# Score bound of the slots' attention as a second product into the score bank, with query norms summed for all heads in the query stage

## The diff under test

Scores now stay in their bank. A second product adds minus the bound to the bank that holds the scores: a matrix `ck` that is zero but for one row (minus the largest key norm of the head, times 1.02), times `sq`, whose row h holds the norms of the queries of head h. ScalarE takes the exponential straight from the bank; VectorE's subtraction and its buffer `sb` are gone, and the score bank is freed by the exponential. The squared queries are made by VectorE in the query stage and summed there by TensorE for all heads into one bank for each range, with a selector that puts head h in row h; their square roots are made once at the head of the attention stage. The QN pieces leave the attention stage. VectorE, not ScalarE, copies the FV products out of their bank. `ck` is made by VectorE once a head, from a square root that ScalarE makes of the largest key norm.

```diff
@@ plan_ffn, prep
             rest = [("KN", h, ch) for ch in range(max(nk - 2, 0), nk)]
-            rest += [("QN", h, r) for r in range(self.NR)]
@@ pe_q
                 i.then_inc(s["fq"], c.up("fq", n))
+                if n >= 2:
+                    self.pe_qnorm(pe, n - 2)
+        for n in range(H * r.NR - 2, H * r.NR):
+            self.pe_qnorm(pe, n)
+
+    def pe_qnorm(self, pe, n):
+        r, b, s, c = self.r, self.b, self.s, self.c
+        h, k = divmod(n, r.NR)
+        cw = r.ranges[k][3]
+        if n == 0:
+            pe.wait_ge(s["pz"], c.at("pz", ("q", r.NR - 1)))
+        pe.wait_ge(s["q2"], c.at("q2", n))
+        pe.matmul(self.width(b.ps[2 + k][:, 0:cw], k), b.cb[:, B_SEL + 15 - h:B_SEL + 143 - h],
+                  self.width(b.q2[n % 2][:, 0:cw], k), start=(h == 0), stop=(h == H - 1)
+                  ).then_inc(s["qn"], c.up("qn", n))
+    def dve_q(self, dve):
+        r, b, s, c = self.r, self.b, self.s, self.c
+
+        dve.wait_ge(s["scp"], c.at("scp", 4 * r.OT - 1))
+        for k in range(r.NR):
+            dve.memset(b.ps[2 + k][:], 1.0).then_inc(s["pz"], c.up("pz", ("q", k)))
+        for n in range(H * r.NR):
+            h, k = divmod(n, r.NR)
+            _, _, c0, cw = r.ranges[k]
+            q = b.q[:, h, c0:c0 + cw]
+            dve.wait_ge(s["qe"], c.at("qe", n))
+            if n >= 2:
+                dve.wait_ge(s["qn"], c.at("qn", n - 2))
+            dve.tensor_tensor(b.q2[n % 2][:, 0:cw], q, q, op=ALU.mult).then_inc(s["q2"], c.up("q2", n))
@@ pe_tile
+                pe.wait_ge(s["sqn"], c.at("sqn", ("q", r.NR - 1)))
+                pe.wait_ge(s["ck"], c.at("ck", h))
             if ti >= 2:
-                pe.wait_ge(s["sub"], c.at("sub", ti - 2))
-            pe.matmul(self.width(b.ps[2 + ti % 2][:, 0:cw], k), b.fk[h % 2][:, j * P:(j + 1) * P],
-                      self.width(b.q[:, h, c0:c0 + cw], k), start=True,
+                pe.wait_ge(s["ex"], c.at("ex", ti - 2))
+            sc = self.width(b.ps[2 + ti % 2][:, 0:cw], k)
+            pe.matmul(sc, b.fk[h % 2][:, j * P:(j + 1) * P], self.width(b.q[:, h, c0:c0 + cw], k),
+                      start=True, stop=False)
+
+            pe.matmul(sc, b.ck[h % 2][:], self.width(b.sq[:, c0:c0 + cw], k), start=False,
                       stop=True).then_inc(s["fs"], c.up("fs", ti))
@@ act_s4, once ahead of the pieces
+        act.wait_ge(s["qn"], c.at("qn", H * r.NR - 1))
+        for k, (_, _, c0, cw) in enumerate(r.ranges):
+            ln = b.rd[k % 2][:, 0:cw]
...
+            act.activation(ln, b.ps[2 + k][:, 0:cw], AF.Ln, bias=b.cf[:, F_TINY:F_TINY + 1]
+                           ).then_inc(s["act"], c.up("act", ("qn", k)))
+            act.wait_ge(s["act"], c.at("act", ("qn", k)))
+            act.activation(b.sq[:, c0:c0 + cw], ln, AF.Exp, scale=0.5
+                           ).then_inc(s["sqn"], c.up("sqn", ("q", k)))
@@ act_s4, pieces (the squares, logarithms and exponentials of QN and the copy of FV are removed)
+            elif x[0] == "KN" and x[2] == nk - 1:
+
+                h = x[1]
+                km, sk = b.kma[:, h % 2:h % 2 + 1], b.skm[:, h % 2:h % 2 + 1]
+                act.wait_ge(s["kma"], c.at("kma", h))
...
+                act.activation(sk, km, AF.Ln, bias=b.cf[:, F_TINY:F_TINY + 1]
+                               ).then_inc(s["act"], c.up("act", ("km", h)))
+                act.wait_ge(s["act"], c.at("act", ("km", h)))
+                act.activation(sk, sk, AF.Exp, bias=b.cf[:, F_SLACK:F_SLACK + 1], scale=0.5
+                               ).then_inc(s["skm"], c.up("skm", h))
@@ act_tile
-            act.wait_ge(s["sub"], c.at("sub", ti))
+            act.wait_ge(s["fs"], c.at("fs", ti))
...
-            act.activation(b.pb[ti % 6][:, 0:cw], b.sb[ti % 3][:, 0:cw], AF.Exp
+            act.activation(b.pb[ti % 6][:, 0:cw], b.ps[2 + ti % 2][:, 0:cw], AF.Exp
@@ dve_s4
+                    dve.wait_ge(s["skm"], c.at("skm", h))
+                    if h >= 2:
+                        dve.wait_ge(s["fs"], c.at("fs", (h - 1) * r.TL - 1))
+                    dve.tensor_scalar(b.ck[h % 2][:], b.cb[:, B_ONE:B_ONE + P],
+                                      b.skm[:, h % 2:h % 2 + 1],
+                                      b.cf[:, F_NEYE + h:F_NEYE + h + 1], op0=ALU.mult,
+                                      op1=ALU.mult).then_inc(s["ck"], c.up("ck", h))
+            else:
+                g, t = x[1], x[2]
+                dve.wait_ge(s["fp"], c.at("fp", m))
+                if g >= 2 and t == 0:
+                    dve.wait_ge(s["fa"], c.at("fa", 4 * (g - 1) * r.TL - 1))
+                dve.tensor_copy(b.vg[g % 2][:, t, :], ps[:]).then_inc(s["fve"], c.up("fve", m))
@@ dve_tile
-            dve.wait_ge(s["fs"], c.at("fs", ti))
-            dve.wait_ge(s["c"], c.at("c", r.fidx[("QN", h, k)]))
-            if ti >= 3:
-                dve.wait_ge(s["ex"], c.at("ex", ti - 3))
-            dve.tensor_tensor(b.sb[ti % 3][:, 0:cw], b.ps[2 + ti % 2][:, 0:cw],
-                              b.c[h % 2][:, c0:c0 + cw], op=ALU.subtract
-                              ).then_inc(s["sub"], c.up("sub", ti))
```

More of the change, by code:

```diff
@@ L30 @@
 U_F1, U_F2, U_WD, U_N = 160, 224, 288, 289
-F_VEC, F_IOTA, F_EYE, F_ONE, F_KCOL, F_B, F_EPS, F_EPS1, F_TINY, F_N = \
-    0, 96, 608, 736, 864, 880, 881, 882, 883, 884
+F_VEC, F_IOTA, F_EYE, F_ONE, F_KCOL, F_B, F_EPS, F_EPS1, F_TINY, F_SLACK, F_NEYE, F_N = \
+    0, 96, 608, 736, 864, 880, 881, 882, 883, 884, 885, 901
 GNW, GNB, LN1S, LN1B, LN2S, LN2B = range(6)
 B_EYE, B_MASK, B_TRI, B_ONE, B_MEAN, B_MEANC, B_A1, B_A0, B_C6, B_N = \
-    0, 128, 512, 640, 768, 896, 1024, 1152, 1280, 1344
+    0, 128, 512, 640, 768, 896, 1024, 1152, 1312, 1376
+B_SEL = B_A0 + 17
 def chunks(total, w=512):
@@ L380, in __init__ @@
         self.kma = m.new("kma", [P, 2], F32)
+        self.skm = m.new("skm", [P, 2], F32)
         self.ring = [m.new(f"ring{i}", [P, C], BF16) for i in range(8)]
@@ L470, in __init__ @@
         self.fk = [m.new(f"fk{i}", [P, TK], BF16) for i in range(2)]
-        self.c = [m.new(f"c{i}", [P, OWN], F32) for i in range(2)]
+        self.sq = m.new("sq", [P, OWN], BF16)
+        self.ck = [m.new(f"ck{i}", [P, P], BF16) for i in range(2)]
         assert m.top <= z2
@@ L475, in __init__ @@
         self.k2 = [m.new(f"k2{i}", [P, 512], BF16) for i in range(2)]
-        self.q2 = [m.new(f"q2{i}", [P, W], BF16) for i in range(2)]
         self.rd = [m.new(f"rd{i}", [P, W], F32) for i in range(2)]
@@ L482, in __init__ @@
         self.pb = [m.new(f"pb{i}", [P, W], BF16) for i in range(6)]
-        self.sb = [m.new(f"sb{i}", [P, W], F32) for i in range(3)]
+        m.top = z3d
+        self.q2 = [m.new(f"q2{i}", [P, W], BF16) for i in range(2)]
         m.top = x0
@@ L1475, in pe_s4 @@
                             self.pe_tile(pe, ti, ones)
-            elif kind == "KN":
+            else:
                 h, ch = x[1], x[2]
@@ L1480, in pe_s4 @@
                 pe.matmul(ps[:, 0:cw], ones, b.k2[(h * nk + ch) % 2][:, 0:cw], start=True,
[L1481 to L1486, removed]
                           stop=True).then_inc(s["fp"], c.up("fp", m))
@@ L1507, in ffreed @@
             return [("fve", m)]
-        if x[0] == "KN":
-            return [("kmx", m)]
-        return [("act", ("c1", m))]
+        return [("kmx", m)]
     def pe_tile(self, pe, ti, ones):
@@ L1574, in act_s4 @@
         self.rows_landed(act)
+        act.wait_ge(s["qn"], c.at("qn", H * r.NR - 1))
+        for k, (_, _, c0, cw) in enumerate(r.ranges):
+            ln = b.rd[k % 2][:, 0:cw]
+            if k >= 2:
+                act.wait_ge(s["sqn"], c.at("sqn", ("q", k - 2)))
+            act.activation(ln, b.ps[2 + k][:, 0:cw], AF.Ln, bias=b.cf[:, F_TINY:F_TINY + 1]
[3 more added lines that the diff above has]
+                           ).then_inc(s["sqn"], c.up("sqn", ("q", k)))
+        act.wait_ge(s["sqn"], c.at("sqn", ("q", r.NR - 1)))
         for what, x in self.ffn_steps():
@@ L1579, in act_s4 @@
             m = r.fidx[x]
-            ps = b.ps[m % 2]
             if what == "begin":
[L1583 to L1591, removed]
                 continue
-            if x[0] != "FK":
-                act.wait_ge(s["fp"], c.at("fp", m))
             if x[0] == "FK":
@@ L1603, in act_s4 @@
                                ).then_inc(s["k2"], c.up("k2", m))
[L1604 to L1611, removed]
-                if h >= 2:
[L1613 to L1619, removed]
+            elif x[0] == "KN" and x[2] == nk - 1:
+                h = x[1]
+                km, sk = b.kma[:, h % 2:h % 2 + 1], b.skm[:, h % 2:h % 2 + 1]
+                act.wait_ge(s["kma"], c.at("kma", h))
+                if h >= 2:
+                    act.wait_ge(s["ck"], c.at("ck", h - 2))
+                act.activation(sk, km, AF.Ln, bias=b.cf[:, F_TINY:F_TINY + 1]
[3 more added lines that the diff above has]
+                               ).then_inc(s["skm"], c.up("skm", h))
     def act_tile(self, act, ti):
@@ L1651, in dve_s4 @@
```

(21 more changed lines are left out.)

## The program it belongs to

```python
def transformer_layer(x, ...):
    xn = layer_norm(x, ln1_scale, ln1_bias)
    q = (xn @ wq.T).reshape(B, S, H, DH)          # H = 16 heads, DH = 128
    k = (xn @ wk.T).reshape(B, S, H, DH)
    v = (xn @ wv.T).reshape(B, S, H, DH)
    scores = jnp.einsum('bqhd,bkhd->bhqk', q, k) / np.sqrt(DH)
    scores = jnp.where(causal, scores, -1e9)
    attn = jax.nn.softmax(scores, axis=-1)
    ctx = jnp.einsum('bhqk,bkhd->bqhd', attn, v).reshape(B, S, D)
    x = x + ctx @ wo.T
    xn2 = layer_norm(x, ln2_scale, ln2_bias)
    return x + gelu(xn2 @ w_ff1.T) @ w_ff2.T
...
output = jnp.where(d == 0, out0, jnp.where(d == 1, out1, out2))   # d: route of the token
...
x = x + s * silu(output)                                          # x: (4, 2048, 2048)
```

## Where the time went without the edit

| What | us |
|---|---|
| Time, median of 3 runs (lowest to highest) | 2458.21 (2422.05 to 2582.75) |
| The profiled execution's own time | 2432.39 |
| Its span, core 0 (the slowest; even role) | 2430.6 |
| Span of core 1 (odd role) | 2393.2 |
| Spans of all 8 cores | 2378.7 to 2430.6 |
| Core 0, 1100 to 1700 us (600 us of the attention stage): PE busy | 395.01 |
| the same: VectorE (DVE) busy | 341.46 |
| the same: ScalarE (ACT) busy | 337.67 |

### Profiler output for the unedited kernel

How to read it: one execution, slowest core, us unless ns; L and a number is a source line. 1 busy time by engine, 2 the same in 40 slices (tenths; PEclk the granted TensorE clock), 3 DMA queues, 4 the chain that set the end, 5 groups by cost and what they waited for, 6 DMA issues and landing times. The chain is left out here.

```text
span 2430.6 us, 38505 instructions; the slowest of 8 cores (2378.7 to 2430.6 us)
## 1 busy us (share of the span) xinstructions
PE 1854.1 (76%) x15142; PEld 1222.3 (50%) x15270; DVE 1222.1 (50%) x2290; ACT 909.5 (37%) x1744; POOL 273.9 (11%) x409
## 2 busy tenths in 40 slices
PE   3699999998899778987666767665937999995342
PEld 1344555555465223743333333332827999994231
DVE  3497777776532655215554645566581412314232
ACT  2300233334322544434555555566765032142010
POOL 0000000000111000100000000000101111113653
PEclk8899999999999998999888888986968999997565
DMA  9475443442236588933121020110816999997842
GB/s 258 181 179 131 117 107 94 113 115 46 55 79 196 136 203 194 182 53 70 18 44 18 9 52 9 30 36 14 190 37 115 172 170 169 168 167 129 120 94 69
DMA packets 82574, 263.66 MB, mean 108 GB/s; under 512 B 11806, under 2 KB 22046, under 8 KB 76882
## 3 DMA queue, kind: packets, MB, share of 16 engines
q0 software_dynamic: 49120, 168.00, 39.9%
q1 hardware_dynamic: 33268, 93.10, 11.9%
HBM read 374.37 MB, written 36.70 MB: 169 GB/s over the span
## 5 line engine op out<-in xcount | busy, mean ns | idle before, releaser
L871 PE MATMUL ps<-a_xn,a_ring 128*128 128x512 bf16 (+1 forms) x2255 | 434.9, 346 | 7.0 <-ACT a_sg L1025 3.0
L1944 POOL DMA_DIRECT2D a_ring<-wu x273 | 145.5, 538 | 2013.5 <-PE ps L871 421.0
L871 PEld LDWEIGHTS ps<-a_xn,a_ring 128*128 128x128 bf16 x2304 | 225.1, 98 | 181.0 <-issue 8.3
L1911 DVE TENSOR_TENSOR a_x<-ps,a_x 128x384 f32<-128x384 f32 (+1 forms) x192 | 115.1, 602 | 374.6 <-PE ps L1856 287.9
L1696 DVE TENSOR_TENSOR a_sb<-ps,a_c 128x384 f32<-128x384 f32 (+1 forms) x336 | 188.1, 578 | 220.1 <-PE ps L1525 219.7
L1856 PE MATMUL ps<-a_h,a_ring 128*128 128x0 bf16 x3072 | 231.9, 239 | 69.7 <-issue 69.7
L1856 PEld LDWEIGHTS ps<-a_h,a_ring 128*128 128x128 bf16 x3072 | 219.7, 102 | 81.1 <-issue 80.9
L1856 PE MATMUL ps<-a_x2n,a_ring 128*128 128x0 bf16 x3072 | 215.8, 233 | 49.6 <-ACT a_x2n L1779 30.8
L1629 ACT ACTIVATE a_pb<-a_sb 128x384 bf16<-128x384 f32 (+1 forms) x336 | 176.9, 541 | 202.2 <-DVE a_sb L1696 170.3
L1856 PEld LDWEIGHTS ps<-a_x2n,a_ring 128*128 128x128 bf16 x3072 | 209.4, 99 | 55.6 <-ACT a_x2n L1779 30.0
L1468 PE MATMUL ps<-a_ring,a_xn 128*128 128x512 bf16 x618 | 180.6, 425 | 41.2 <-DVE a_fk L1672 18.2
(11 more groups left out here) (190 smaller groups left out, 2596.5 us busy)
## 6 DMA issues: line engine op xcount, KB each, us to landing
a_ring<-wu POOLq DMA_DIRECT2D x273, 512.0 KB, 7.5
a_xb<-x_all SPq DMA_DIRECT2D x20, 1024.0 KB, 6.4
a_tab<-tabf SPq DMA_DIRECT2D x16, 1280.0 KB, 8.1
a_xp<-x_all SPq DMA_DIRECT2D x40, 256.0 KB, 5.6
out_own<-a_yo SPq DMA_DIRECT2D x40, 256.0 KB, 5.0
xn_rows<-a_xt SPq DMA_DIRECT2D x10, 512.0 KB, 2.9
xs_rows<-a_xs SPq DMA_DIRECT2D x4, 1280.0 KB, 11.3
a_xnp<-xn_rows SPq DMA_DIRECT2D x40, 128.0 KB, 4.7
```

The source lines that it names most:

```text
L871: i = pe.matmul(ps[:, 0:cw], wt[:, ct * P:(ct + 1) * P], b.xn[:, ct, r.L * P + c0:r.L * P + c0 + cw], start=(ct == 0), stop=(ct == CT - 1))
L1911: dve.tensor_tensor(x2, b.ps[n % 6][:, 0:cw], x2, op=ALU.add).then_inc(s["f2e"], c.up("f2e", n))
L1944: pool.dma_start(out=b.ring[slot][:], in_=d["wu"][src]).then_inc(s[w], c.up(w, key, 16))
```

## Expected

TensorE, busiest in attention yet idle about a third, waits on the engines carrying tiles and bounds. Ended waits less added products and chain save 84 us (core 0), 24 us (core 1): 2370 us, 8 in 10 between 2325 and 2420.

## On the chip

The edit saved 6.1% of the run time.

The changed kernel takes 2292.37 us (median, 2275.31 to 2314.18) against 2441.08 us (2422.05 to 2582.75) for the kernel before, timed together; the ratio is 0.9392 (95% interval 0.9227 to 0.9557), 6.1% faster. In some executions the cores of one die have a lower granted clock and the time is longer (2314.18 us of the changed kernel is one); the ratio compares the others. The forecast was 2370 us with a range of 2325 to 2420. Its slowest core is core 3 (2273.5 us), an odd one, with core 1 at 2270.6 and core 0 at 2232.4.

The account below looks back on a forecast made before the run.

Parts of the forecast that it names:

- the query-norm waits end: Attention stage: TensorE's waits for ScalarE's squared queries end as QN pieces leave, 90.8 us on core 0, 53.6 on core 1.
- the new wait for the chain that makes the bound: Attention stage, a head's first tile: waits up to 2.1 us for `ck`, about 20 us on core 0, 10 on core 1.
- the sum: Attention stage: core 0 saves 91 - 20 - 24 + 28 + 9 = 84 us; core 1 54 - 10 - 32 + 12 = 24 us.
- half of the waits for the subtraction's buffer: Attention tiles: without the subtraction, half the waits for VectorE go, 28 us on core 0 and 12 us on core 1.
- the product: Attention stage: one short added TensorE product a tile, at 0.07 us, 24 us on an even and 32 on an odd core.
- Half of the wait for the value copies: Attention stage, core 0: half of the wait for the FV copy goes as VectorE is relieved, 9 us.
- the odd cores set the time: Whole kernel: core 1 would end near 2369 us, core 0 near 2347, so odd cores set the time, near 2370.
- the saving reaches the end: Behind the attention stage both cores read weights without a pause, so the stage's saving should reach the kernel's end.
- The rival: Tile loop held by exponential freeing two score banks and by `ck`; old waits return, near 2450 us; slower given 0.07.

## Review

### Why the prediction was right in direction and far too small

**The main cause.** The change takes two obstacles out of the attention stage, each of which held TensorE up: the query norms made piece by piece, for which TensorE waited on ScalarE, and VectorE's turn in every score tile. Putting the query-norm pieces back into the changed kernel lengthened the stage by 94 us on an odd and 135 us on an even core; putting VectorE's subtraction back lengthened it by 75 and 93 us; both together cost 170 and 213 us and made the kernel 1.4% slower than before the change (ratio 1.0143, interval 1.0116 to 1.0170). The second product that replaces the subtraction cost 21 us on an odd and 6 us on an even core, by the run without it. The change itself took the stage from 749 to 629 us on an odd core, 120 us, and from 661 to 466 us on an even one, 196 us. Both put-backs together cost 50.5 and 17.6 us more than that, and the second product, which stays in that run, is only 21 and 6 us of it; so 94 and 75 us show that each obstacle counts, and are not exact shares of the 120.

**Right that the query-norm waits end, wrong in what that is worth.** The prediction took the largest wait of the profile, 54 us on an odd and 91 us on an even core, as gone, and it is gone. Less the new wait for the chain that makes the bound, that was 44 and 71 us in the sum; the pieces put back measured 94 and 135. The wait was too small as the price of these pieces. The wait is what TensorE stood still; behind three such stalls of about 2 us, four 512-column products took 1.91 us instead of 1.03, on an even core of the kernel before. With the pieces back in the changed kernel, only 54 of the 94 us on the odd core were idle time (idle 45.0 to 98.9 us); busy time grew by 40 us, of which the query-norm products themselves are 13 us, while the granted clock fell from 0.99 to 0.93. On the odd core 94 us is probably more than the pieces cost in the kernel before: in that run their waits were 12 us longer, with the new chain for the bound ahead of the first square, and the query-norm products took 476 ns at the median, where they had taken 323.

**Wrong: half of the waits for the subtraction's buffer.** On the odd core, which sets the time, this is the step that failed by most. The prediction credited taking VectorE out of the tile's way with 12 us on the odd core and 28 us on the even one, half of one named wait. The run with the subtraction put back measured 75 and 93 us. Two things were left out. The kernel gives VectorE its work as one list, in which the subtractions stand among the copies of the keys: the odd core waited 32 us for those before (16.4 + 9.6 + 5.7) and 13 us after (4.6 + 6.0 + 2.1). For the copies of the values, which were ScalarE's before and are VectorE's after, it waited 27 us before and 15 us after (13.4 + 1.2); with the copies back on ScalarE and the subtraction still gone, 21 us. The prediction gave the odd core nothing for either. In the run with the subtraction put back, 20 us of the odd core's added time was the named wait, 39 us were waits for these copies, both in VectorE's list there; with other waits 5 us shorter that makes 54 us of idle time. The other 21 us were busy time: the clock was 0.99 without the subtraction and 0.96 with it.

**Wrong: busy time was taken as fixed.** The sum subtracted idle time and added the new products at full price. In fact TensorE's busy time in the stage fell, with 464 products added and 32 taken away on the odd core, from 603.8 to 584.2 us, and on the even core from 445.4 to 390.9 us, at a granted clock that went from 0.94 to 0.99 and from 0.86 to 0.98. That the clock followed the stalls was shown by filling them in the kernel before with products of no use: the even core's stage became 19 us shorter although work was added, its clock rose from 0.86 to 0.95, and the kernel took 0.9937 of the time (interval 0.9875 to 0.9999); on the odd core this was worth 3 us. The Trainium skill, "TensorE: Matmul & The Clock Gate", section "What's actually happening", says that half speed is TensorE's resting state and that activity lifts it to full; this case agrees, in that products of no use raised the clock. On the odd core the same large product took 379 ns at the median and 634 ns at the longest before, and none took over 390 ns after.

**Put too high: the product and the chain for the bound.** 0.07 us a tile, 32 us on the odd and 24 us on the even core, was forecast; 21 and 6 us were measured in the stage. The wait of a head's first tile for the chain that makes the bound was forecast at 10 and 20 us; it is 7.2 and 7.9 us. Half of the wait for the value copies, 9 us, was credited on the even core; that wait is 19 us after and was 18 before. Their move from ScalarE to VectorE did nothing there (463.9 us with them back on ScalarE, 465.7 without) and was worth 5 us on the odd core.

**Right: the odd cores set the time, and the saving reaches the end.** Stage and span shrank by the same amount, 120 and 123 us on an odd core, 196 and 198 us on an even one. The rival, that the old waits return under new names with two score banks freed by the exponential (near 2450 us), is seen at a small scale: TensorE waits for the exponential 29.5 us on the even and 5.5 us on the odd core, where it had waited 55.4 and 23.4 us for the subtraction.

**Still open.** With the query-norm pieces and the subtraction both put back the odd core's stage is 50.5 us longer than before the change; 9.4 us of that is idle time and 41.1 us busy time, at a clock of 0.91 against 0.94. The product is 21 us of it; the rest was not divided further. No run took one obstacle alone out of the kernel before, and none put the subtraction back with the value copies on ScalarE, as they were; what each is worth by itself there is not shown.

### What to carry to other kernels

When an engine that does short work stands in the way of every tile, price taking it out by all the waits on its queue, not by the wait that bears its name: here putting it back cost 75 us on an odd core, with the value copies in its queue too, against 23 us of named wait. When a wait of TensorE goes, look whether the products behind it run at the lower clock: their busy time shrinks too, and a small product added to TensorE can be cheaper than a pass of an engine that looks idle on the mean. And a sequence in which one engine makes the input, TensorE one product, and the same engine the output, piece by piece, is worth moving to where another engine has time, or doing for all pieces at once: here, put back piece by piece, it cost 94 and 135 us.

### What the runs showed of the hardware

Behind three stalls of 2.06, 2.03 and 1.82 us with one product between them, the next eight large products ran at half speed (1.91 and 1.82 us for four, against 1.03), at a granted clock of 0.52; after that it was 1.00. The product behind the second stall already took 0.48 us for 384 columns, against 0.32 for the shortest of its form.

The exponential reads the score bank (in PSUM, the memory that TensorE writes its products to) faster than the float buffer that stood in front of it (in SBUF). These are the changed kernel, and then the run with the subtraction put back, both on core 1 (count, busy us and mean ns, idle before):

```profile
L1654 ACT ACTIVATE b_pb<-ps 128x384 bf16<-128x384 f32 x464 | 219.8, 488 | 273.1 <-PE ps L1557 272.8
```

```profile
L1656 ACT ACTIVATE b_pb<-b_sb 128x384 bf16<-128x384 f32 x464 | 237.2, 521 | 336.3 <-DVE b_sb L1737 333.0 <-PE ps L1581 2.2
```

It is 488 against 521 ns for 384 columns, 33 ns less. The Trainium skill, "VectorE: DVE Perf Modes", section "The TRN2 errata — SBUF-src ops pay a fixed extra latency per instruction", gives ScalarE a fixed part of 224 cycles from SBUF and 172 from PSUM at 1.2 GHz, an estimate of 43 ns from that page's figures; the trace agrees in direction, with about three quarters of the size.
